# Output projection as three products of rounded operands, with x's rounded parts kept in DRAM

## The diff under test

The values' sums go into U, a ring of four slots, and are normalised there in place. ScalarE then copies a normalised pair to AH, which rounds it, and GpSimd subtracts to get AL. W_out is split the same way, once. The projection of a pair becomes WOH x AH, WOL x AH and WOH x AL. In the last sequence the last four pairs are projected as before, from U and WO. XH and XL shrink from eight slots to two; the parts of every x are written to a DRAM tensor and read back for the staging of the next sequence and for the cell's output. The raw x of sequences 3 to 7 lie in tiles that are used later for other things (x 6 and 7 are loaded a second time), XN takes the standardised x, and two standardisations come one or two stretches earlier. The cell's first gate stands ahead of the projection, and the wait for the joined output only before the third gate.

```diff
-        XH = sb("XH", [P, N, L], f32r)
-        XL = sb("XL", [P, N, L], f32r)
+        XH = sb("XH", [P, 2, L], f32r)
+        XL = sb("XL", [P, 2, L], f32r)
+        WOH = sb("WOH", [P, PAIRS, D], f32r)
+        WOL = sb("WOL", [P, PAIRS, D], f32r)
-        PV2 = sb("PV2", [P, 2, L])
-        AT = sb("AT", [P, PAIRS, L])
+        U = sb("U", [P, 4, L])
+        AH = sb("AH", [P, PAIRS, L], f32r)
+        AL = sb("AL", [P, PAIRS, L], f32r)
-        XR = sb("XR", [P, N - 3, TB, D])
+        XN = sb("XN", [P, 3, TB, D])
+        x_store = nc.dram_tensor("x_store", [N, 2, P, L], f32, kind="Internal").ap()
-        def unnormalised(s):
-            return AT[:, s % PAIRS, :] if s % PAIRS >= 2 else PV2[:, s % PAIRS, :]
+        def joined(s):
+            return U[:, s % 4, :]
-        STANDARDISED = {(0, 0): 2, (2, 0): 3, (2, 1): 4, (3, 0): 5, (4, 0): 6, (5, 0): 7}
+        STANDARDISED = {(0, 0): 2, (2, 0): 3, (2, 1): 4, (3, 0): 5, (3, 1): 6, (4, 0): 7}
...
 # SyncE
-            def stage_x(n):
-                sp.wait_ge(xl_done, n + 1 if isinstance(n, int) else N)
-                sp.dma_start(XSH[:, :].bitcast(f32), XH[:, n, :].bitcast(f32)).then_inc(d_xs, 16)
-                sp.dma_start(XSL[:, :].bitcast(f32), XL[:, n, :].bitcast(f32)).then_inc(d_xs, 16)
+            def store_x(n):
+                sp.wait_ge(xl_done, n + 1)
+                sp.dma_start(x_store[n, 0, :, :], XH[:, n % 2, :].bitcast(f32)).then_inc(d_store[n % 2], 16)
+                sp.dma_start(x_store[n, 1, :, :], XL[:, n % 2, :].bitcast(f32)).then_inc(d_store[n % 2], 16)
+            def load_x(n, hi, lo, landed):
+                for i in range(2):
+                    if not isinstance(n, int) or n % 2 == i:
+                        sp.wait_ge(d_store[i], 32 * (n // 2 + 1) if isinstance(n, int) else 32 * (N // 2))
+                sp.dma_start(hi.bitcast(f32), x_store[n, 0, :, :]).then_inc(landed, 16)
+                sp.dma_start(lo.bitcast(f32), x_store[n, 1, :, :]).then_inc(landed, 16)
...
+                    if 0 < cell_step(n, j) < N:
+                        store_x(cell_step(n, j))
                     if not (first and j == 0):
                         spread_divisors(n, j)
+                    if j == 0 and cell_step(n, j) == N:
+                        sp.wait_ge(state_done, N + 1)
+                        if last:
+                            load_x(0, XH[:, 1, :], XL[:, 1, :], d_first)
+                        load_x(n - 1, XH[:, 0, :], XL[:, 0, :], d_last)
...
-                        stage_x(n + 1)
+                        load_x(n + 1, XSH[:, :], XSL[:, :], d_xs)
...
 # GpSimd
-            def normalise(n, t, s, first):
+            def normalise(t, s):
                 pool.wait_ge(rd_done, t + 1)
                 pool.wait_ge(pv_evac, t + 1)
-                if first and s < 2:
-                    pool.wait_ge(xt_done, s + 1)
-                elif s % PAIRS == 0:
-                    pool.wait_ge(o_done, n)
-                nc.gpsimd.tensor_tensor(AT[:, s % PAIRS, :], unnormalised(s), RD[:, s % 2, :],
-                                        ALU.mult).then_inc(norm_done, 1)
+                nc.gpsimd.tensor_tensor(joined(s), joined(s), RD[:, s % 2, :], ALU.mult).then_inc(norm_done, 1)
+            def lo_out(t, s):
+                pool.wait_ge(ah_done, t + 1)
+                nc.gpsimd.tensor_tensor(AL[:, s % PAIRS, :], joined(s), AH[:, s % PAIRS, :],
+                                        ALU.subtract).then_inc(al_done, 1)
...
-                        normalise(n, t - 2, s - 2, first)
-                        normalise(n, t - 1, s - 1, first)
+                        normalise(t - 2, s - 2)
+                        normalise(t - 1, s - 1)
+                        lo_out(t - 2, s - 2)
+                        lo_out(t - 1, s - 1)
+                    if first and j == 0:
+                        pool.wait_ge(wo_hi, 1)
+                        nc.gpsimd.tensor_tensor(WOL[:, :, :], WO[:, :, :], WOH[:, :, :], ALU.subtract).then_inc(wo_lo, 1)
...
 # ScalarE
-            def evac_pv(n, t, s):
+            def evac_pv(t, s):
                 act.wait_ge(pv_done, t + 1)
-                start = isinstance(n, int) and n == 0
-                if start:
-                    if s == 2:
-                        act.wait_ge(xt_done, 3)
-                elif s in (0, 1):
-                    act.wait_ge(norm_done, t - 7)
-                elif s == 2:
-                    act.wait_ge(o_done, n)
-                nc.scalar.copy(unnormalised(s), value_banks[s % 2]).then_inc(pv_evac, 1)
+                wait(act, al_done, t - 3)
+                if isinstance(t, int) and t == 2:
+                    act.wait_ge(bn_done, TB * N)
+                nc.scalar.copy(joined(s), value_banks[s % 2]).then_inc(pv_evac, 1)
+            def hi_out(n, t, s):
+                act.wait_ge(norm_done, t + 1)
+                if s == 0:
+                    wait(act, o_done, n)
+                nc.scalar.copy(AH[:, s % PAIRS, :], joined(s)).then_inc(ah_done, 1)
...
                     if not (first and j == 0):
-                        evac_pv(n, t - 1, s - 1)
+                        evac_pv(t - 1, s - 1)
+                    if not (first and j < 2):
+                        hi_out(n, t - 3, s - 3)
...
                     exps(t, s, 0)
...
-                    evac_pv(n, t, s)
+                    evac_pv(t, s)
+                    if first and j == 0:
+                        act.wait_ge(ld_wo, 16)
+                        nc.scalar.copy(WOH[:, :, :], WO[:, :, :]).then_inc(wo_hi, 1)
+                    elif not (last and j == 3):
+                        hi_out(n, t - 2, s - 2)
...
 # TensorE
             def project_out(dst, pairs=range(PAIRS)):
                 for c in pairs:
-                    last = nc.tensor.matmul(dst, WO[:, c, :], AT[:, c, :], start=(c == 0), stop=(c == PAIRS - 1))
+                    for i, (stationary, moving) in enumerate([(WOH[:, c, :], AH[:, c, :]), (WOL[:, c, :], AH[:, c, :]),
+                                                              (WOH[:, c, :], AL[:, c, :])]):
+                        last = nc.tensor.matmul(dst, stationary, moving, start=(c == 0 and i == 0),
+                                                stop=(c == PAIRS - 1 and i == 2))
...
+            def project_whole(dst, pairs):
+                for c in pairs:
+                    last = nc.tensor.matmul(dst, WO[:, c, :], joined(c), start=False, stop=(c == PAIRS - 1))
...
                     if r < N:
                         pe.wait_ge(v_evac, 6 + t)
                         pe.wait_ge(gw_lo, 2)
+                        gates(r, 4 * (t + 4), (0,))
+                    if j == 1 and not first:
...
+                        pe.wait_ge(wo_lo, 1)
+                        pe.wait_ge(al_done, 8 * n)
+                        project_out(mx[:, 1, :])
+                    if r < N:
+                        gates(r, 4 * (t + 4), (1,))
                         if j == 1 and not first:
                             pe.wait_ge(o_evac, n)
-                        gates(r, 4 * (t + 4))
+                        gates(r, 4 * (t + 4), (2,))
...
                     if last and j == 3:
                         pe.wait_ge(pv_evac, t)
-                        pe.wait_ge(norm_done, 8 * N - 4)
+                        pe.wait_ge(al_done, 8 * N - 4)
                         project_out(mx[:, 0, :], range(PAIRS - 4))
                         pe.wait_ge(norm_done, 8 * N - 2)
-                        project_out(mx[:, 0, :], range(PAIRS - 4, PAIRS - 2))
+                        project_whole(mx[:, 0, :], range(PAIRS - 4, PAIRS - 2))
```

More of the change, by code:

```diff
@@ L90, in build_block, with blocks_of @@
         rstd = sb("rstd", [P, N, TB])
-        x_at = AT[:, 0:3, :].rearrange("p n (b d) -> p n b d", d=D)
+        def blocks_of(tile):
+            return tile.rearrange("p (b d) -> p b d", d=D)
+        x_later = [blocks_of(OT[:, :]), blocks_of(TG[:, :])]
         def x_raw(n):
-            return x_at[:, n, :, :] if n < 3 else XR[:, n - 3, :, :]
+            if n < 3:
+                return XN[:, n, :, :]
+            return (blocks_of(OT[:, :]), blocks_of(TG[:, :]), RES[:, :, :], blocks_of(U[:, 2, :]),
+                    blocks_of(U[:, 3, :]))[n - 3]
+        x_store = nc.dram_tensor("x_store", [N, 2, P, L], f32, kind="Internal").ap()
         W_raw = probs[:, 0, :, :, :].rearrange("p a b l -> p (a b l)")[:, 0:3 * DIM]
@@ L162, in build_block @@
         out_turned = sem("out_turned")
+        wo_hi, wo_lo, ah_done, al_done = sem("wo_hi"), sem("wo_lo"), sem("ah_done"), sem("al_done")
+        ld_again = [sem("ld_again6"), sem("ld_again7")]
+        d_store, d_last, d_first = [sem("d_store_even"), sem("d_store_odd")], sem("d_last"), sem("d_first")
         early_in, early_turned, early_done, early_out = sem("early_in"), sem("early_turned"), sem("early_done"), sem("early_out")
@@ L201, in _ @@
         def _(sp):
-            sp.dma_start(x_raw(0), data_t[:, 0, :, :]).then_inc(ld_x0, 16)
```

(115 more changed lines are left out.)

## The computation

```python
def reference(data, W_qkv, b_qkv, W_out, b_out, ...):      # data [8, 512, 128], f32
    xn = _layernorm(data)
    qkv = xn @ W_qkv + b_qkv                               # W_qkv [128, 3072]
    q, k, v = (each reshaped to 16 heads of 64)
    attention = softmax(einsum('nqhd,nkhd->nhqk', q, k) / 8, axis=3)
    out = einsum('nhql,nlhd->nqhd', attention, v).reshape(8, 512, 1024)
    attn = out @ W_out + b_out                             # W_out [1024, 128]
    for xt in xn:                                          # the cell, eight steps
        f, i = sigmoid(xt @ wf.T + c @ uf.T + bf), sigmoid(xt @ wi.T + c @ ui.T + bi)
        c = f * c + i * tanh(xt @ wc.T + c @ uc.T + bc)
    h = tanh(einsum('tbi,oi->tbo', xn, wo) + c @ uo.T + bo)
    return data + attn + h
```

## The kernel as it stood

| | |
|---|---|
| time, median of 3 | 840.63 us (840.39 to 841.77) |
| profiled execution | 840.77 us, its span 839.0 us |
| PE busy | 820.5 us, 98% |
| GpSimd (POOL) busy | 571.4 us, 68% |
| VectorE (DVE) busy | 546.3 us, 65% |
| ScalarE (ACT) busy | 447.3 us, 53% |
| granted TensorE clock | 1.00 |

### One profiled run, no edit

How to read it: one execution, slowest core, us unless ns; L and a number is a source line. 1 busy time by engine, 2 the same in 40 slices (tenths; PEclk the granted TensorE clock), 3 DMA queues, 4 the chain that set the end, 5 groups by cost and what they waited for, 6 DMA issues and landing times.

```text
span 839.0 us, 15124 instructions
## 1 busy us (share of the span) xinstructions
PE 820.5 (98%) x5337; PEld 466.1 (56%) x5337; DVE 546.3 (65%) x723; ACT 447.3 (53%) x577; POOL 571.4 (68%) x297
## 2 busy tenths in 40 slices
PE   5999999999999999999999999999999999999997
PEld 3655655555565645555555545556555545566442
DVE  6868667664776647675676647766576647677443
ACT  5746755554566635554566525555555525666340
POOL 4737786783586737777677737787577748886484
PEclk9999999999999999999999999999999999999999
DMA  8000000000000000000000000000000000010010
GB/s 251 2 2 26 4 2 14 2 27 2 14 2 15 27 2 15 14 1 25 1 14 14 1 26 13 1 14 26 1 14 14 1 26 12 3 27 15 2 27 13
DMA packets 57493, 14.92 MB, mean 18 GB/s; under 512 B 47826, under 2 KB 55024, under 8 KB 57456
## 3 DMA queue, kind: packets, MB, share of 16 engines
q1 hardware_dynamic: 57408, 14.42, 7.7%
q10 hardware_dynamic: 48, 0.02, 0.0%
HBM read 7.09 MB, written 2.36 MB: 11 GB/s over the span
## 4 chain that ended last, share of the span: by engine, by line
PE 91%; POOL 4%; DVE 2%; ACT 1%; issue 1%; DMA 1%; ACTq 0%; POOLq 0%; DVEq 0%
PE st L896 20%; PE misc L910 13%; PE pv L910 13%; PE st L834 9%; PE mx L882 8%; PE st L902 6%; PE mx L936 6%; PE st L929 4%; PE misc L817 3%; PE mx L817 3%; PE pv L834 3%; PE misc L834 2%; POOL PSUMK L351 1%; POOL PSUMK L344 1%; POOL PSUMK L338 1%; DVE NM L614 1%
## 5 line engine op out<-in xcount | busy, mean ns | idle before, releaser
L614 DVE TENSOR_REDUCE NM<-mx 128x2 f32<-128x1024 f32 x256 | 313.8, 1226 | 168.9 <-PE mx L882 168.8
L449 ACT ACTIVATE probs<-st 128x1024 f32<-128x1024 f32 x256 | 256.1, 1026 | 67.8 <-PE st L902 61.5
L338 POOL TENSOR_TENSOR PSUMK<-probs 128x1024 f32<-128x1024 f32 x64 | 154.0, 2406 | 194.2 <-ACT probs L449 194.2
L351 POOL TENSOR_TENSOR PSUMK<-PSUMK,probs 128x1024 f32<-128x1024 f32 x64 | 153.2, 2394 | 6.6
L344 POOL TENSOR_TENSOR PSUMK<-PSUMK,probs 128x1024 f32<-128x1024 f32 x64 | 153.0, 2390 | 6.6
L910 PE MATMUL misc<-probs,VALL 128*64 128x512 f32 x512 | 122.2, 599 | 0.0
L910 PE MATMUL pv<-probs,VALL 128*64 128x512 f32 x512 | 117.2, 599 | 0.0
L882 PE MATMUL mx<-KH,QH 64*128 64x512 f32 x512 | 107.2, 413 | 1.9 <-DVE NM L614 1.6
L896 PE MATMUL st<-QH,KH 64*128 64x512 f32 x512 | 103.6, 400 | 1.2 <-ACT probs L449 1.2
L896 PE MATMUL st<-QH,KL 64*128 64x512 f32 x512 | 101.6, 390 | 0.0
L902 PE MATMUL st<-MROW,ONEROW 64*128 64x512 f32 x512 | 101.3, 390 | 0.0
(11 more groups left out here) (178 smaller groups left out, 1196.4 us busy)
## 6 DMA issues: line engine op xcount, KB each, us to landing
MROW<-TT SPq DMA_DIRECT2D x256, 1.0 KB
XSH<-XH SPq DMA_DIRECT2D x8, 256.0 KB, 2.4
XSL<-XL SPq DMA_DIRECT2D x8, 256.0 KB, 2.4
RX<-R SPq DMA_DIRECT2D x124, 2.0 KB, 1.8
RES<-in_L_attn_data_dram SPq DMA_DIRECT2D x28, 64.0 KB, 2.1
out_dram<-RES SPq DMA_DIRECT2D x28, 64.0 KB, 1.9
probs<-in_L_attn_W_qkv_dram SPq DMA_DIRECT2D x3, 512.0 KB, 5.9
RX<-R SPq DMA_DIRECT2D x62, 4.0 KB, 1.8
```

The costliest lines, as they stand in the source:

```text
L338: nc.gpsimd.tensor_tensor(PSUMK[:, s % 2, :, :], e[:, :, 0, :], e[:, :, 1, :], ALU.add).then_inc(sum_part, 1)
L351: nc.gpsimd.tensor_tensor(PSUMK[:, s % 2, :, :], PSUMK[:, s % 2, :, :], probs[:, s % 2, :, 3, :], ALU.add).then_inc(sum_done, 1)
L449: nc.scalar.activation(probs[:, s % 2, :, u, :], st[:, u % 2, :, :], ACT.Exp, scale=SCALE).then_inc(exp_done, 1)
L614: nc.vector.tensor_reduce(NM[:, s % 2, 0:2 * TB].rearrange("p (h b) -> p h b", h=2)[:, :, b], mx[:, :, :], AX.X, ALU.max, negate=True).the ...
```

## On the chip

Change in run time: -1.3%.

The kernel takes 829.72 us after the change (median of 4 runs, 828.81 to 832.26) against 841.05 us before (median of 4, 840.39 to 841.77): ratio 0.987, 95% interval 0.9846 to 0.9894. The profiled executions span 828.0 and 839.0 us.

The account below looks back on a forecast made before the run. It took TensorE to bound the kernel where the change acts: 840.6 us less 11.4 us for the projections plus 2.0 us of allowed costs gave 831.2 us; it predicted 831.0 us, range 828.0 to 836.0.

Parts of the forecast that it names:

- The gain of the seven full projections: On TensorE, 24 rounded products at 0.23 us (5.5 us) replace a 7.03 us projection: 1.5 us less each, 10.7 us in seven.
- The order of the gates: On TensorE, inside the stretch of an output projection, nothing waits; the sum gave no gain for reordering.
- ScalarE's copies: A 0.59 us copy fits the 0.69 us before the first exponential; 0.05 us allowed in each of 31 stretches, 1.5 us.
- the way to the other side that it named: ScalarE's copy misses its gap, 0.59 us paid in each of 31 stretches, 18.3 us: 847.5 us; chance of slower 0.04.
- GpSimd's subtractions: Two subtractions, 2.5 us, and their wait for the copies fit GpSimd's idle 4.33 us after the second normalisation.
- The stores and loads of x: DRAM stores, an earlier standardisation and larger staging transfers lie in the first two batches or off the chain; 0.5 us allowed.
- The tail: The eighth projection, half converted (four pairs of eight), falls from 3.5 to 2.8 us, 0.7 us less.

## Review

### Why the prediction came out right, and where its terms were off

The main cause of the measured 11.3 us (841.05 to 829.72 us) is the projection itself: 24 products of rounded operands take 5.56 us on TensorE, start to start, where the eight f32 products took 6.96 us, and TensorE bounds that stretch. With one f32 product for each pair put back, and all else left as after the change, the kernel took 840.3 us (0.9981 of the kernel before, which took 841.96 us beside it) and each such stretch was 1.4 us longer again. The second cause is a reordering that came with the change, worth 2.3 us.

- **The total.** It said 831.0 us with 828.0 to 836.0; it is 829.72. (Its own sum gives 831.2; the forecast was put 0.2 us lower without a reason.) The direction and the main mechanism were right, but the closeness is in part luck: it counted 1.3 us too much for the projections and the tail, left out 2.3 us that the order of the gates gave, and allowed 2.0 us of cost where 1.4 were measured.
- **The gain of the seven full projections.** It said 1.5 us each, 10.7 us. It is 1.40 us each, 9.8 us: the spacing of the products, 0.232 us, was right (24 of them are 5.56 us), but it compared 5.5 us with the 7.03 us of the block of f32 matmuls, which reaches past the start of the next matmul; start to start the block is 6.96 us. The page "FP8 and Floating Point Precision" of the Trainium skill, section TensorE Precision Notes, counts a true f32 product as four passes. An estimate from that page's count is 32 passes against 24, a quarter off 6.96 us, 5.22 us; the trace has 5.56 us, a fifth off.
- **The order of the gates.** It said that inside the stretch of a projection nothing waits, which it read from the third sequence, and the sum had no term for the order. For the second sequence that is wrong, and this is its missing step. In the second sequence's second stretch TensorE had stood idle 0.78 us ahead of the projection and 1.05 us behind it. Moving the first gate ahead and the wait for the joined output to the third gate took 2.29 us out of that stretch in the kernel before, with nothing else changed. The timed runs have 838.34 against 841.96 us, 3.6 us less, but the profiled spans have 2.8 us, of which 0.36 us lie in the first 56 us, where the two kernels are alike.
- **ScalarE's copies.** It said that the copy of about 0.6 us fits the 0.69 us ahead of the first exponential with 0.1 us to spare, and allowed 1.5 us. It fits, with 0.25 us to spare: the first exponential starts 0.93 us behind the first reduction, before it was 0.92 us, and from the third sequence on the stretches with no projection keep their length. Done twice, the copy makes the first exponential of the third sequence's second stretch 0.31 us late and that stretch 0.31 us longer; the whole kernel takes 840.5 us. So the way to the other side that it named, a copy that does not fit and makes the exponential late, is real, and the kernel sits 0.25 us short of it. But it priced that way too high, at the whole copy in each stretch, 18.3 us: only what goes beyond the gap is paid, 0.31 us of a second copy of 0.62 us, and 10.4 us in all.
- **The one place where the copy costs.** In the third stretch of the first sequence ScalarE also reloads its table for the exponential, 1.28 us, and that load comes behind the new copy. The first exponential starts 1.92 us behind the first reduction instead of 1.40 us, 0.52 us late. The stretch is 0.88 us longer, and 0.66 us longer again with the copy doubled. Of the rest, 0.34 us are TensorE's longer wait for the x that GpSimd standardises there, 0.75 us instead of 0.41 us; why GpSimd comes to it later still than the exponential, no run here takes apart. The page "ScalarE: Activation LUTs" of the Trainium skill, section What ACT_TABLE_LOAD costs, has about 1283 ns for the load, and the trace agrees with 1.28 us. Timeline of the kernel after:

```profile
85.57 0.62 ACT L494 CAST AH<-U 128x512 fp32r<-128x512 f32 x1
86.21 1.28 ACT L502 ACT_TABLE_LOAD   x1
...
88.58 0.19 PEld L958 LDWEIGHTS st<-QH,KH 64*128 64x128 f32 x2 [1.25 <-ACT probs L502]
...
100.61 0.63 PE L868 MATMUL pv<-ident,XN 128*128 128x128 f32 x4 [0.75 <-POOL XN L349]
```

  and of the kernel before, where the wait of TensorE's weight load is 0.72 us:

```profile
85.20 1.28 ACT L449 ACT_TABLE_LOAD   x1
...
87.57 0.19 PEld L896 LDWEIGHTS st<-QH,KH 64*128 64x128 f32 x2 [0.72 <-ACT probs L449]
...
99.25 0.63 PE L806 MATMUL pv<-ident,XR 128*128 128x128 f32 x4 [0.41 <-POOL XR L307]
```

- **GpSimd's subtractions.** It said that they fit its idle time of 4.33 us, and they do, with 0.98 us left in a short stretch. Done twice they cost 9.4 us of span (839.1 us): 4.8 us in nine short stretches, at whose end TensorE waits up to 0.66 us for GpSimd's last sum; 2.3 us in one stretch of the second sequence, where GpSimd is late with a multiplication, ScalarE's copy waits for it and the exponentials behind the copy come late; and 2.2 us in the tail.
- **The stores and loads of x.** It allowed 0.5 us for these and the earlier standardisations. No stretch but those named changes its length for good (one of the second sequence is 0.41 us longer and the next 0.40 us shorter). The first stretch, up to VectorE's transposition of its four sums at 56 us, is 0.52 us longer, but it differed by 0.36 and 0.50 us between two other pairs of kernels that are alike up to there, so no cause is put to it. In the trace after the change none of TensorE's listed waits ends with a transfer from or to the DRAM tensor. Keeping x on the chip with the new products was not tried.
- **The tail.** It said 0.7 us for the half-converted last projection; the tail, the last 31 us from VectorE's last such transposition on, is 0.28 us shorter. The projection does take 0.66 us less (5.35 to 4.69 us for its first six pairs, start to start), but TensorE then waits 0.70 us instead of 0.22 us for GpSimd's last sum.

The sum as measured: -9.8 (seven projections) - 2.3 (order) - 0.3 (tail) + 0.9 (the stretch with the table load) + 0.5 (first stretch) = -11.0 us, the difference of the spans.

### What to carry to other kernels

Where TensorE follows one matmul with the next, price a replacement from start to start and not from the length of a block; three rounded products for one f32 product were worth a fifth of the projection here. Helpers that prepare the operands are free only in gaps of the same stretch: measure the gap in front of the first dependent operation. On ScalarE 0.25 us were left, and one more copy of 0.62 us there cost about 0.3 us in nearly every stretch; on GpSimd about 1 us was left, and two more subtractions cost 0.3 to 0.7 us in nine of the short stretches. Read a diff for moved waits too: a reordering beside the main edit gave a fifth of the gain.

### What the runs showed of the hardware

In the tail after the change VectorE multiplies two on-chip tiles, 128x512, twice. The first took 0.65 us and began 0.23 us ahead of one of GpSimd's sums; the second took 2.88 us, with GpSimd's sums beside it nearly throughout. With the f32 products put back the two took 4.95 us together and held TensorE for 1.35 us. The page "GPSIMD Engine Reference" of the Trainium skill, section Key points, says that GpSimd shares its on-chip memory interfaces with VectorE and that VectorE instructions with two such inputs contend; the trace agrees. The group from the view of tile U, kernel after (shortest, median, longest in ns):

```profile
L713 DVE TENSOR_TENSOR U<-U,RD x2: 648/1765/2882, 805.8 to 806.4; 128x512 f32<-128x512 f32 x2
```

A second pair stands in the kernel before. VectorE's addition of two on-chip tiles, 128x512, took 0.68 us where GpSimd had ended its work 0.47 us earlier (at 224.56), and 1.38 us in the next sequence, where GpSimd multiplied two on-chip tiles beside it:

```profile
225.03 0.68 DVE L675 TENSOR_TENSOR RES<-TG,RES 128x512 f32<-128x512 f32 x1
...
325.46 1.38 DVE L675 TENSOR_TENSOR RES<-TG,RES 128x512 f32<-128x512 f32 x1
```
